# Expert products and contexts leave PSUM by ScalarE and are combined by GpSimd, with a freer order of steps

**Profile.** How to read it: one execution, slowest core, us unless ns; L and a number is a source line. 1 busy time by engine, 2 the same in 40 slices (tenths; PEclk the granted TensorE clock), 3 DMA queues, 4 the chain that set the end, 5 groups by cost and what they waited for, 6 DMA issues and landing times.

```text
span 240.3 us, 7232 instructions
## 1 busy us (share of the span) xinstructions
PE 229.6 (96%) x2752; PEld 141.0 (59%) x2752; DVE 210.3 (88%) x536; ACT 184.1 (77%) x395; POOL 80.0 (33%) x134
## 2 busy tenths in 40 slices
PE   7999999999999999999999999999999999999923
PEld 3486647646566445465765666676666666666511
DVE  3599999999999999999999999999999979943144
ACT  3475877886999857789985589998578987899810
POOL 7997759371463120037020003420020420252010
PEclk9999999999999999999999999999999999999985
DMA  5400000000000001000000100000100000000000
GB/s 156 151 5 0 5 1 5 1 3 3 3 0 8 3 0 46 1 3 0 5 4 0 46 1 3 5 0 3 27 0 4 0 4 26 3 1 3 26 1 22
DMA packets 6818, 3.48 MB, mean 14 GB/s; under 512 B 1656, under 2 KB 6656, under 8 KB 6784
## 3 DMA queue, kind: packets, MB, share of 16 engines
q1 hardware_dynamic: 6208, 2.56, 3.8%
q10 hardware_dynamic: 576, 0.46, 0.6%
HBM read 1.84 MB, written 1.05 MB: 12 GB/s over the span
## 4 chain that ended last, share of the span: by engine, by line
PE 80%; DVE 16%; ACT 2%; issue 1%; POOLq 0%; POOL 0%; DVEq 0%
PE ctx_ps L1103 27%; PE ps L1063 18%; PE ps L1078 18%; DVE part_max L853 12%; PE ps L1123 3%; PE ps L1193 3%; PE ps L1179 2%; PE ctx_ps L1111 2%; PE ps L1164 2%; PE ps L1086 2%; PE ps L1157 2%; ACT probs L759 1%; PE ps L1173 1%; PE ps L1186 1%; DVE max_piece L941 1%
## 5 line engine op out<-in xcount | busy, mean ns | idle before, releaser
L853 DVE TENSOR_REDUCE part_max<-ps 128x1 f32<-128x512 f32 (+3 forms) x288 | 170.0, 650 | 1.8 <-PE ps L1078 0.8
L759 ACT ACTIVATE probs<-ps 128x512 f32<-128x512 f32 x208 | 104.3, 607 | 16.9 <-PE ps L1063 15.9
L1078 PE MATMUL ps<-k_stack,q_stack 48*128 48x512 f32 (+6 forms) x320 | 93.5, 415 | 0.1
L1063 PE MATMUL ps<-q_stack,k_stack 64*128 64x256 f32 (+3 forms) x512 | 89.2, 322 | 0.1
L1103 PE MATMUL ctx_ps<-probs,v_aug 128*32 128x256 f32 (+3 forms) x1024 | 75.0, 399 | 0.1
L1063 PEld LDWEIGHTS ps<-q_stack,k_stack 64*128 64x128 f32 x512 | 60.5, 185 | 18.3 <-DVE part_max L853 6.2
L1078 PEld LDWEIGHTS ps<-k_stack,q_stack 48*128 48x128 f32 (+1 forms) x320 | 49.4, 185 | 25.9 <-DVE part_max L853 10.8
L729 POOL TENSOR_SCALAR_AFFINE_SELECT probs<-probs 128x512 f32<-128x512 f32 x32 | 20.3, 640 | 106.4 <-ACT probs L759 76.8
L756 ACT ACTIVATE probs<-ps 128x512 f32<-128x512 f32 (+3 forms) x96 | 41.8, 498 | 11.4 <-PE ps L1063 11.0
L1103 PEld LDWEIGHTS ctx_ps<-probs,v_aug 128*32 128x32 f32 x1024 | 25.2, 109 | 20.7 <-issue 5.5
L1086 PE MATMUL ps<-mask_half,ident_half 64*128 64x64 bf16 x256 | 25.2, 195 | 0.0
(11 more groups left out here) (93 smaller groups left out, 150.6 us busy)
## 6 DMA issues: line engine op xcount, KB each, us to landing
x_sb<-in_L_attn_hidden_states SPq DMA_DIRECT2D x3, 256.0 KB, 6.1
out_x<-result SPq DMA_DIRECT2D x2, 256.0 KB, 2.4
q_stack<-max_row SPq DMA_DIRECT2D x32, 2.0 KB
out_x<-result SPq DMA_DIRECT2D x4, 128.0 KB, 1.8
x_sb<-in_L_attn_hidden_states SPq DMA_DIRECT2D x2, 128.0 KB, 3.1
wmod<-in_L_wmod ACTq DMA_DIRECT2D x1, 256.0 KB, 4.5
q_stack<-max_row SPq DMA_DIRECT2D x16, 4.0 KB
wmod<-in_L_wmod ACTq DMA_DIRECT2D x1, 128.0 KB, 3.1
```

The costliest lines, as they stand in the source:

```text
L759: drained(act.activation(probs[:, :, prob_columns(b)].rearrange("p (n e) q -> p e n q", e=2)[:, e], bank.rearrange("p (n q) -> p n q", n=2 ...
L853: dve.tensor_reduce(part_max[:, n % 2, i, heads[0]:heads[-1] + 1:2, c], banks[:, 0, 0:len(heads) * width].rearrange("p (e k) -> p e k", k= ...
L1063: last = pe.matmul(out_at, k_stack[at:at + TILE, p, j * P:(j + 1) * P], q_stack[at:at + TILE, p // 2, tile + q0 // P:tile + tiles, p % 2, ...
L1078: last = pe.matmul(banks[:, 0, m * width:(m + 1) * width], q_stack[at:at + max_rows, p // 2, tile, p % 2, :], k_stack[at:at + max_rows, p, ...
```

**Timings so far.**

- time, median of 3 runs: 242.7 us
- span of the profiled execution: 240.3 us
- TensorE busy: 229.6 us (96%)
- VectorE busy: 210.3 us (88%)
- ScalarE busy: 184.1 us (77%)
- GpSimd busy: 80.0 us (33%)
- chain that ended last: TensorE 80%, VectorE 16%, ScalarE 2%
- granted TensorE clock, 228 us to the end: 0.67
- ScalarE, exponential of 512 columns (L759): 607 ns

**Reference program.**

```python
mod = (_silu(L0_c) @ L0_wmod).reshape(1, 6, 1, -1)
sa, ca, ga, sb, cb, gb = (mod[:, i] for i in range(6))   # ga, gb: at least 0.25 in size
h = _layernorm(x) * (1 + ca) + sa
x = x + ga * _L0_attn_ref(h, Wq, Wk, Wv)
h = _layernorm(x) * (1 + cb) + sb
x = x + gb * _L0_ffn_ref(h, gate_W, expert_W, out_W)

# attention
scores = einsum('bhqd,bhkd->bhqk', q, k) / hd ** 0.5
probs = softmax(where(causal, scores, -inf))
context = einsum('bhqk,bhkd->bhqd', probs, v)
# experts
p = softmax(x @ gate_W.T)
tpi = (p > 0.3).astype(int32)
cnt = sum(tpi[:, :, None] == arange(E)[None, None, :], axis=1)
scale = cnt * p
final = einsum('neh,ne->nh', einsum('nd,ehd->neh', x, expert_W), scale)
out = final @ out_W.T
```

**Change tried.** Three things change. The products of the experts, in all blocks but the last, are scaled by ScalarE on their way out of PSUM (a new step `ffn_rows`), and GpSimd adds them to x in two additions over the block. The transposed contexts, in all items but the last two, are copied from PSUM by ScalarE (`context_rows`); VectorE takes the reciprocal from SBUF (`context_inv`), and GpSimd multiplies and adds. The steps that stood in a fixed lead and in one stream of ends are now in streams of their own (L, W, K, C, F), with a new order string; the three groups of warm-up matmuls, which stood at the start, stand in the tail. Blocks of two tiles take one PSUM bank for their experts where they took two, and some constants of the cost estimate differ.

```diff
-LOAD = {"rows": 95, "full": 95, "columns": 25}
+LOAD = {"rows": 95, "full": 50, "columns": 35}
...
+def turned(n):
+    return ("context_t" if by_vec_add(n) else "context_rows", n)
+def context_steps(n):
+    return [("context", n), turned(n)] + ([] if by_vec_add(n) else [("context_inv", n)]) + [("context_add", n)]
+def experts(k):
+    return ("ffn" if k == NB - 1 else "ffn_rows", k)
...
-    lead = [("loaded", g) for g in range(NG)] + [("warm", WARM[0]), ("spread_zeros",), ("half_rows", 0)]
...
-        E=ends, X=[(name, n) for n in range(NI) for name in ("max_reduce", "max_high", "max_sum", "max_t")],
+        L=begin, W=[("warm", k) for k in range(len(WARM))],
+        K=[("spread_zeros",), ("half_rows", 0), ("spread_rows",), ("half_rows", 1), ("value_zeros",)],
+        C=contexts, F=[s for k in range(NB) for s in finish(k)],
...
     if s[0] in PAIR_STAGES:
-        return 2
+        return BLOCKS[s[1]][1] // 2
...
-    "VTTBTTTTVAABMMBMAAATMABMMBMBMMAMMMVMMXAABXMBXMXMVMMMMBAVVMMTAAMABMMSSMXMTSASXMXMMMMATSSASMMMSMSPSMMM"
...
-    "ESSSSESESPEEPEPEEESSSSPPSSSSSSPPPPPPPPEEEEEEEEEEEEEEEEEEE")
+    "KLLKKLLLLTLLLLTTKLVLAATLTTTVTTTAAAAAABMMMAAMAABBMMMMABMMMMAXAMXBTXMMXBBBMMMAMMVBMMMMAAAAMBXSSXKMMASX"
...
+    "XXFFSFFFFPCCCFFFFSSSSSSPPPPPSSSSSSSPPPPCFSSSSSFFPPPCFFFSSSSSFSPPPPCPPPCFFFCCFWFFFFFFFFFFFFFWW")
...
# GpSimd
-                    pool.wait_ge(vec_drained, vec_slot[("context_t", n)] + 1)
+                    scaled = ctx_norm[:, n % 2, 0:tiles, :]
+                    pool.wait_ge(inv_ready, n + 1)
+                    pool.tensor_tensor(scaled.rearrange("p t (h d) -> p t h d", h=HALF), ctx_rows[:, n % 2, 0:tiles, :, 0:HD],
+                                       sum_inv[:, n % 2, 0:tiles, :].unsqueeze(3).broadcast_to([P, tiles, HALF, HD]),
+                                       ALU.mult).then_inc(ctx_scaled, 1)
+                    pool.wait_ge(ctx_scaled, n + 1)
...
+                elif step[0] == "ffn_rows":
+                    pool.wait_ge(act_drained, act_slot[step] + 1)
+                    pool.tensor_tensor(result[:, g % 2, 0:tiles], result[:, g % 2, 0:tiles], x_sb[:, first:first + tiles, :],
+                                       ALU.add).then_inc(experts_added, 1)
+                    pool.wait_ge(experts_added, 2 * g + 1)
+                    pool.tensor_tensor(result[:, g % 2, 0:tiles], result[:, g % 2, 0:tiles], second[:, 0:tiles],
+                                       ALU.add).then_inc(experts_added, 1)
...
# ScalarE
+                elif step[0] == "context_rows":
+                    drained(act.copy(ctx_rows[:, n % 2, 0:tiles],
+                                     bank[:, 0:tiles * P].rearrange("p (t h v) -> p t h v", t=tiles, h=HALF)[:, :, :, 0:HD + 1]))
...
+                elif step[0] == "ffn_rows":
+                    act.wait_ge(scale_ready, g + 1)
...
+                    for t in range(tiles):
+                        for e in range(2):
+                            instruction = act.activation(second[:, t, :] if e else result[:, g % 2, t, :], flat[:, t, e, :],
+                                                         ACT.Copy, scale=expert_scale[:, g % 2, t, e:e + 1])
+                    drained(instruction)
...
# VectorE
+                elif step[0] == "context_inv":
+                    dve.wait_ge(act_drained, act_slot[turned(n)] + 1)
...
+                    dve.reciprocal(sum_inv[:, n % 2, 0:tiles, :], ctx_rows[:, n % 2, 0:tiles, :, HD]).then_inc(inv_ready, 1)
```

More of the change, by code:

```diff
@@ L84 @@
 BANK = 512
-ACT_STAGES = {"spread", "project_wide", "weights", "gated_weights", "expert_out", "norm_t", "values", "scores", "norm2_t"}
+ACT_STAGES = {"ffn_rows", "context_rows", "spread", "project_wide", "weights", "gated_weights", "expert_out", "norm_t", "values", "scores", "norm2_t"}
 VEC_STAGES = {"modulation", "gates", "project", "maxima", "context_t", "logits", "ffn"}
-PAIR_STAGES = {"ffn"}
-COLUMN_STAGES = {"probs_v", "values", "project", "project_wide", "logits", "ffn"}
+PAIR_STAGES = {"ffn", "ffn_rows"}
+COLUMN_STAGES = {"probs_v", "values", "project", "project_wide", "logits", "ffn", "ffn_rows"}
 def key_tiles(n):
@@ L218, in by_vec_add @@
     return n >= NI - 2
+def turned(n):
[4 more added lines that the diff above has]
+    return ("ffn" if k == NB - 1 else "ffn_rows", k)
 def finish(k):
     return (token_stats("stats2", k) + [("normalize2", k), ("norm2_t", k), ("logits", k), ("gate_shift", k)]
-            + [("gate", k, m) for m in range(GATE_STEPS)] + [("ffn", k)])
+            + [("gate", k, m) for m in range(GATE_STEPS)] + [experts(k)])
 def pe_mode(s):
@@ L254, in estimate @@
     if kind == "warm":
-        return [(None, WARM_NS * s[1])], [], 0
-    if kind in ("context", "context_t", "context_add", "max_t"):
+        return [(None, WARM_NS * WARM[s[1]])], [], 0
+    if kind in ("context", "context_t", "context_rows", "context_inv", "context_add", "max_t"):
         share = BLOCKS[s[1] // 2][1] / TG
@@ L285, in estimate @@
         "max_sum": (0, [("vec", 82)], 100),
-        "context_add": (0, [("vec", 335) if kind == "context_add" and by_vec_add(s[1]) else ("pool", 620)], 100),
+        "context_add": (0, [("vec", 335) if kind == "context_add" and by_vec_add(s[1]) else ("pool", 1320)], 100),
         "max_t": (0, [("vec", 130 / share), ("sp", 2400 / share)], ROWS_TO_SCORES),
         "context": (0, [("act", 465)], 200),
-        "context_t": (440, [("vec", 730)], 200), "logits": (900, [("vec", 340)], 300),
+        "context_t": (440, [("vec", 730)], 200), "context_rows": (440, [("act", 227 + 60 / share)], 200),
+        "context_inv": (0, [("vec", 20 + 65 / share)], 200), "logits": (300, [("vec", 340)], 300),
         "gate_shift": (0, [("act", 120)], 200), "gate": (0, [("vec", 110)], 100),
+        "ffn_rows": (1750, [("act", 1440), ("pool", 1240)], 200),
         "ffn": (1750, [("vec", 2150)], 200)}[kind]
@@ L298, in stage_streams @@
     maxima = [maxima_units(n) for n in range(NI)]
-    lead = [("loaded", g) for g in range(NG)] + [("warm", WARM[0]), ("spread_zeros",), ("half_rows", 0)]
[L300 to L305, removed]
-    return lead, dict(
-        E=ends, X=[(name, n) for n in range(NI) for name in ("max_reduce", "max_high", "max_sum", "max_t")],
-        A=[("project", 1, 1), ("project", 1, 0)] + low_spreads(1)
+    lead = [("loaded", g) for g in range(NG)]
+    begin = [("tile_stats", "stats", 0), ("weights",), ("silu",), ("mean_var", "stats", 0), ("stats", 0),
+             ("tile_stats", "stats", 1), ("mean_var", "stats", 1), ("stats", 1), ("modulation",), ("normalize", 0),
+             ("normalize", 1), ("norm_t", 0), ("norm_t", 1)]
+    contexts = [s for n in range(NI) for s in context_steps(n)]
+    return lead, dict(
+        L=begin, W=[("warm", k) for k in range(len(WARM))],
+        K=[("spread_zeros",), ("half_rows", 0), ("spread_rows",), ("half_rows", 1), ("value_zeros",)],
+        C=contexts, F=[s for k in range(NB) for s in finish(k)],
+        X=[(name, n) for n in range(NI) for name in ("max_reduce", "max_high", "max_sum", "max_t")],
+        A=[("project", 0, 1), ("project", 0, 0)] + low_spreads(0) + [("project", 1, 1), ("project", 1, 0)] + low_spreads(1)
         + [s for g in range(SPLIT_GROUPS, NG) for s in prepare(g)[1:4] + low_spreads(g)],
@@ L311, in stage_streams @@
         T=[s for g in range(SPLIT_GROUPS, NG) for s in token_stats("stats", g) + [("normalize", g)]],
-        V=[("value_zeros",), ("gates",), ("scale_weights",), ("gated_weights",)] + [("values", g) for g in range(NG)] + [("expert_out",)],
+        V=[("gates",), ("scale_weights",), ("gated_weights",)] + [("values", g) for g in range(NG)] + [("expert_out",)],
         M=[m for n in range(NI) for m in maxima[n]],
@@ L325, in needs_of @@
              ("gated_weights",): [("scale_weights",)], ("expert_out",): [("gated_weights",)],
-             ("norm2_t", 0): [("gated_weights",)]}
+             ("norm2_t", 0): [("gated_weights",)], ("half_rows", 0): [("spread_zeros",)],
+             ("spread_rows",): [("half_rows", 0)], ("half_rows", 1): [("spread_rows",)], ("value_zeros",): [("half_rows", 1)],
+             ("norm_t", 0): [("modulation",)]}
     for n in range(NI):
         if n % 2:
-            needs[("ffn", n // 2)] = [("expert_out",)]
+            needs[experts(n // 2)] = [("expert_out",)]
         needs[("max_reduce", n)] = [maxima[n][-1]]
@@ L334, in needs_of @@
         needs[("context", n)] = [("probs_v", pass_of[last_batch[n]])]
-        needs[("context_t", n)] = [("context", n)]
-        needs[("context_add", n)] = [("context_t", n)]
+        for s, t in zip(context_steps(n)[1:], context_steps(n)[:-1]):
+            needs[s] = [t]
         for m in maxima[n]:
@@ L350, in needs_of @@
         needs[("tile_stats", "stats", g)] = [("loaded", g)]
-        needs[("values", g)] = [("norm_t", g), ("gated_weights",)]
+        needs[("values", g)] = [("norm_t", g), ("gated_weights",), ("value_zeros",)]
         for qk in range(2):
```

(100 more changed lines are left out.)

17 lines of the change are left out of this document (9 added, 8 removed).

**Predicted.** VectorE and TensorE were both taken as close to the limit, neither alone setting the end. From 242.7 us, less 5 (VectorE's relief) and 0.5 (tail), plus 1 (cold start), it predicted 238.2 us, range 231.5 to 244.

**Outcome.** Slower: a run takes 2.9% more time than it did.

The changed kernel takes 249.6 us (median of 4 runs, 247.57 to 250.11), 1.029 times the kernel before, 95% interval 1.0257 to 1.0322. It is about 7 us slower, where 4.5 us faster was forecast. Some executions of these kernels, the one before among them, are a few per cent longer at a lower mean TensorE clock and are left out of the ratios; where no ratio stands, the others are listed.

What follows compares the result with a forecast made beforehand.

Steps and rivals of the forecast that it cites:

- the charge for a cold start: At the start: without the warm-up matmuls the first projections run slowly, charged at 1 us.
- the forecast's sum: Whole kernel: 242.7 us, less 5 and 0.5 us, plus 1 us, about 238.2 us.
- The counter-case: Whole kernel: TensorE limits after 54 us, ScalarE's 10 us delays exponentials, cold start 2 us; about 245 us, slower 0.20.
- ScalarE's added work: Before the tail: 28 scaled copies and 10 context copies add some 10 us, which fit into ScalarE's free time.
- The gain in the middle: Before the tail: TensorE's waits for maxima or in VectorE's order shrink, giving back 5 us of 12.2 us.
- 12.2 us taken from VectorE: Before the tail: about 8.7 us of expert products and about 3.5 us of context multiplication leave VectorE.
- The three groups of instructions that move: On VectorE: expert products cost 5.2 + 4.7 us, context multiplication 4.0 us; most tiles move, a short reciprocal stays.
- The warm-up matmuls in the tail: In the tail, where the granted clock is 0.67: they should give back about 0.5 us.
- ScalarE's room: Between 30 and 180 us: ScalarE has 5 to 6 us free, later given as 4 to 5 us per 30 us.

**Why the prediction was wrong.**

**The main cause is the start.** 238.2 us were forecast, and 249.6 us measured. The change takes the warm-up matmuls from the start to the tail and lets other steps stand ahead of the first norm and its transposition. The first exponential comes at 39.09 us in place of 28.99 us, 10.1 us later, and the whole kernel ends 8.0 us later in the profiles. With every step up to the first scores, the warm-up matmuls among them, back in the old order (the whole start of the old order) and everything else as changed, the first exponential came at 29.90 us and the kernel took 241.4 us in place of 249.6 us, beside 241.8 to 242.1 us of the kernel before.

**The larger part of it is TensorE's clock.** With only the warm-up matmuls back at the start the ratio to the kernel before fell from 1.029 to 1.008; with only the order of the opening steps put back, and the warm-up matmuls left in the tail, from 1.029 to 1.0245. Without the warm-up matmuls the projections took 1.93 us for 16 of 256 columns at 12.5 us and 1.86 us again at 17.4 us, where the kernel before took 1.00 us at 12.8 us, and the slow pace lasted until about 29 us. The Trainium skill says of this, in "TensorE: Matmul & The Clock Gate", Part 1, that "the default state is throttled, and activity releases the throttle"; the traces agree, at 1.93 against 1.00 us for the same products.

**The step that failed is the charge for a cold start.** The prediction saw that the warm-up matmuls were missing and read the right pair of rows, 1.87 against 1.00 us for 16 projection matmuls, but it charged 1 us, the loss of one such group. The price is the loss on all of TensorE's work until its clock rises, and here that time ran to about 29 us: with the warm-up matmuls alone back at the start the kernel came about 5 us nearer to the kernel before, and its first exponential 6.0 us earlier, at 33.12 us. For the rest of the start the sum had no term. The first transposition came 4.7 us later (11.09 against 6.38 us); from there to the first exponential it took 28.00 in place of 22.61 us, another 5.4 us. So the start, priced at 1 us, lost 10.1 us, and with that number the forecast's sum gives 247.3 us; with the 5 us of the warm-up matmuls alone it would have given 242.2 us, no change. The counter-case named the cold start, at 2 us, and took the rest from TensorE's limit and from ScalarE's added work; its 245 us is nearer, by a mechanism that the runs don't show.

**The order of the opening steps was not priced.** GpSimd's 12 selections stand ahead of the first variance, and the gates' product stands ahead of the first transposition on TensorE, where it waits 3.12 us for its weights; the transposition, whose rows were made from 8.31 us on, came only behind it. The same page of the Trainium skill says, in Part 3, "The mechanism", that matmuls keep strict first-in, first-out order; the trace agrees, with the transposition at 11.09 us right behind the gates' product that began at 9.36 us. By itself this order is worth about 1 us: with the old opening order and no warm-up matmuls the transposition began at 6.30 us, but the first exponential only at 36.94 us. Nor do the two repairs add up. With both, the ratio was 1.0114, no better than the 1.008 of the warm-up matmuls alone: TensorE then paused 1.93 us at 14 us, at a step still in the changed order that waited for VectorE, and its clock fell to half from 17.7 to 24.5 us. Only the whole start of the old order gave everything back.

**The gain in the middle was right in sign and put too high.** Forecast were 5 us out of 12.2 us taken from VectorE; from the first exponential to the last product of probabilities and values the kernel needs 195.65 in place of 198.68 us, 3.0 us less, and the variants with other starts give 2.4 to 3.3 us. The three groups of instructions that move fell from 13.9 to 1.9 us, as charged, but VectorE's busy time only by 8.1 us: records of one engine overlap, in the kernel before by 13.3 us (all groups of VectorE add up to 223.6 us, and it is busy for 210.3 us) and in the changed one by 9.5 us. And the prediction took the relief for a gain by itself, which it is not: with the old order kept from first to last, the moved work made the kernel 1.057 times slower, part of it perhaps by a lower clock in those executions; with the new order kept and the work back on VectorE it took 250.6 us, 9 us more than the 241.4 us with it moved. In these runs each order fits its own division of the work, and only the pair together gains its 2.4 to 3.3 us.

**The tail lost 0.9 us in place of gaining 0.5 us.** The changed kernel's tail in order of time:

```profile
237.28 0.73 POOL L721 TENSOR_TENSOR result<-result,x_sb 128x256 f32<-128x256 f32 x1 [8.25 <-ACT second L885]
...
237.80 0.25 DVE L940 BATCH_NORM_AGGREGATE mean_var<-bn 128x2 f32<-128x6 f32 x2
238.08 0.72 POOL L724 TENSOR_TENSOR result<-result,second 128x256 f32<-128x256 f32 x1
238.78 0.23 POOL L683 TENSOR_SCALAR var_eps<-mean_var 128x2 f32<-128x2 f32 x1
...
242.62 1.94 PE L1273 MATMUL ps<-ffn_w,w_sb 128*32 128x256 f32 x16 [0.50 <-DVE shifted L1051]
...
244.62 0.61 DVE L1092 SCALAR_TENSOR_TENSOR result<-ps,expert_scale,x_sb 128x128 f32<-128x128 f32 x2 [0.50 <-PE ps L1273]
```

The last block's variance is ready at 238.05 us and starts on GpSimd at 238.78 us, behind the two additions of the block before; and its expert products start only after VectorE has read the logits, so VectorE waits 0.50 us for them. These two readings are from the trace; no run tried them alone, and taking the additions off GpSimd does not by itself mend the tail: with the moved work back on VectorE in the new order, and the old start, it took 14.02 us. The warm-up matmuls in the tail, from which 0.5 us was expected, bought nothing that shows: the granted clock is 0.57 from 240 us on, the 16 expert products take 1.94 us, as they did in the tail before (at 234.30 us), and with these matmuls put back at the start the tail took 13.70 us in place of 13.56 us.

**The other charges held.** ScalarE's added work was put at 10 us and is 9.0 us, and it did not delay the end: with the old start back, the kernel with the same added work took 241.4 us, no longer than the kernel before. ScalarE's room was given once as 5 to 6 us and once as 4 to 5 us per 30 us; the two stretches shown leave 6.1 and 4.95 us.

**What to carry to other kernels.**

When a change moves or drops warm-up matmuls, price the start by all of TensorE's work up to the point where a repeated group of products reaches its fast duration, and not by one group; here the first took 5 us and the second would have been 1 us. Read a new order string from its first letters: on an engine that works in order, a product whose weights land late should not stand ahead of the chain that feeds everything else; here that order alone was worth about 1 us. A move of work between engines and an order tuned for it are one change: tried singly, the move and the order left this kernel 9 to 14 us slower than the kernel before.

**What the runs showed of the hardware.**

With the warm-up matmuls and the opening steps back but the following steps still in the changed order, TensorE was busy for 0.17 us between 14 and 16 us, and from 17.7 to about 24.5 us its clock was halved; 16 products of 512 columns took 3.12 us from 22.0 us on, and the first exponential came at 33.66 us where it came at 29.90 us without that gap. Between these two kernels a pause of 1.93 us in the start goes with a loss of 3.76 us, about twice its length; they also differ in the order of the steps behind the pause, so the loss is not shown to be the pause's alone.
